# First attention's sums: who multiplies each group's row sums by the inverse denominators

**Trace summary.** The page is one execution under the profiler, slowest core; times in us unless marked ns, Lnnn a source line. Parts: engine busy times, 40 slices in busy tenths (PEclk is TensorE's granted clock), DMA queues, the critical chain, the costliest instruction groups (busy, mean ns, idle before and its releaser), DMA issues. The chain is left out here.

```text
span 6267.4 us, 77416 instructions
## 1 busy us (share of the span) xinstructions
PE 3780.5 (60%) x19710; PEld 2573.1 (41%) x19710; DVE 4077.6 (65%) x13750; ACT 2322.4 (37%) x6168; POOL 4285.1 (68%) x4026
## 2 busy tenths in 40 slices
PE   2777788888378878867674454476737467650000
PEld 1444455555155545545553444355535333330000
DVE  6999799999644444434443566566589677765443
ACT  0000477777411111113443455222235389970000
POOL 5777777777677767767774777477700288875777
PEclk9999899999656556555555555677878788985555
DMA  1111344333233333333453444233236445542221
GB/s 39 48 47 50 112 148 161 128 107 104 77 95 101 96 87 100 96 103 101 150 149 112 118 141 142 98 94 94 83 141 233 171 114 149 148 116 78 88 88 64
DMA packets 413625, 685.15 MB, mean 109 GB/s; under 512 B 283685, under 2 KB 290444, under 8 KB 407978
## 3 DMA queue, kind: packets, MB, share of 16 engines
q1 hardware_dynamic: 282410, 542.14, 24.4%
q0 software_dynamic: 130944, 140.05, 11.3%
HBM read 310.94 MB, written 373.78 MB: 109 GB/s over the span
## 5 line engine op out<-in xcount | busy, mean ns | idle before, releaser
L712 POOL DMA_INDIRECT G<-states,srcq x1568 | 1607.2, 1025 | 489.9 <-issue 476.5
L1787 PE MATMUL PS<-ident,HH 128*128 128x128 f32 x2357 | 532.0, 372 | 937.7 <-ACT AT L2062 278.8
L1351 DVE SCALAR_TENSOR_TENSOR R<-R,same,G 128x64 f32<-128x64 f32 x1568 | 448.5, 286 | 822.9 <-DMA G<-states,srcq 639.1
L1787 PEld LDWEIGHTS PS<-ident,HH 128*128 128x128 f32 x2357 | 373.6, 193 | 1048.7 <-issue 468.4
L2062 ACT COPY AT<-PS 128x512 f32<-128x512 f32 (+1 forms) x494 | 283.7, 580 | 1057.4 <-PE PS L1802 722.8
L1802 PEld LDWEIGHTS PS<-WD,AT 128*128 128x128 f32 x2358 | 500.0, 313 | 180.3 <-issue 179.9
L825 POOL DMA_INDIRECT out_nodes<-O,dstq x392 | 433.1, 1105 | 187.5 <-issue 123.3
L1802 PE MATMUL PS<-WD,AT 128*128 128x64 f32 x2358 | 554.6, 413 | 0.0
L712 POOL DMA_INDIRECT EE<-node_info,srcq x392 | 412.0, 1051 | 133.0 <-issue 133.0
L712 POOL DMA_INDIRECT G<-states,srci x392 | 418.6, 1068 | 119.4 <-issue 117.9
L712 POOL DMA_INDIRECT PG<-in_x,dsti x392 | 408.1, 1041 | 119.4 <-issue 118.5
(11 more groups left out here) (413 smaller groups left out, 9973.4 us busy)
## 6 DMA issues: line engine op xcount, KB each, us to landing
states<-O SPq DMA_DIRECT2D x70, 896.0 KB, 3.7
HH<-states SPq DMA_DIRECT2D x56, 896.0 KB
total<-R SPq DMA_DIRECT2D x56, 896.0 KB, 3.6
XB<-resid SPq DMA_DIRECT2D x42, 896.0 KB, 6.0
states<-HH SPq DMA_DIRECT2D x28, 896.0 KB
G<-states,srcq POOLq DMA_INDIRECT x1568, 2.5
resid<-XB SPq DMA_DIRECT2D x28, 896.0 KB, 6.8
xl_of_src<-O SPq DMA_DIRECT2D x14, 1792.0 KB, 6.8
```

The costliest lines, as they stand in the source:

```text
L712: return pool.indirect_dma_start(to, None, table_, bass.IndirectOffsetOnAxis(ap=idx, axis=0), bounds_check=bound, oob_is_err=False).then_i ...
L1351: row = dve.scalar_tensor_tensor(out=R[:, b, j * D:(j + 1) * D], in0=row_before, scalar=same[:, bass.ds(i * C + j, 1)], in1=G[:, b, j * D: ...
L1787: last = pe.transpose(PS[:, 4 + k, q * P:(q + 1) * P], HH[:, b, (g * G4 + q) * D2:(g * G4 + q + 1) * D2], ident[:])
```

**Timings so far.**

| what | before |
|---|---|
| time, median of 3 runs | 6272.16 us (6269.6 to 6279.62) |
| the profiled execution: its own time | 6269.06 us |
| the profiled execution: its span | 6267.4 us |
| VectorE busy in the span | 4077.6 us (65%) |
| GpSimd busy in the span | 4285.1 us (68%) |
| VectorE's first product of the stage starts at | 4602.94 us |
| the stage's 98 products with `Ec` start between | 4605.2 and 4943.4 us |

**Computes.**

```python
def gatv2(x, edge_index, Wl, bl, Wr, br, att, bias, H, C, concat):
    ...
    p = jnp.exp(e - m[dst])
    z = jax.ops.segment_sum(p, dst, num_segments=n)
    alpha = p / (z[dst] + 1e-16)
    out = jax.ops.segment_sum(xl[src] * alpha[:, :, None], dst, num_segments=n)
    ...
h = gatv2(x, edge_index, Wl1, bl1, Wr1, br1, att1, bias1, H1, C1, True)
h = jax.nn.elu(h)
out = gatv2(h, edge_index, Wl2, bl2, Wr2, br2, att2, bias2, H2, C2, False)
```

**Patch.** GpSimd gets a loop over the 98 groups that waits for the group's sums and writes `HH`; VectorE's own product is dropped. A new semaphore tells GpSimd that the last row of a group is done. GpSimd waits until the chunk two back is stored and its group transposed before it writes over it; VectorE waits until the same group two chunks back was multiplied before it writes over `R`.

```diff
+            for n in range(ALL):
+                i, g = divmod(n, GROUPS)
+                b, at = i % 2, slice(g * G4 * D2, (g + 1) * G4 * D2)
+                pool.wait_ge(s_summed, n + 1)
+                if i >= 2:
+                    if g == 0:
+                        pool.wait_ge(s_st[b], before["sum1", "st"] + 16 * (i // 2))
+                    pool.wait_ge(s_turned, before["sum1", "group"] + n - 2 * GROUPS + 1)
+                pool.tensor_tensor(head_rows(HH[:, b, at]), head_rows(R[:, b, at]), per_head(Ec, i * C + g * G4), ALU.mult).then_inc(s_ready, 1)
...
-                    if i >= 2:
-                        dve.wait_ge(s_st[b], before["sum1", "st"] + 16 * (i // 2))
-                at, first = slice(g * G4 * D2, (g + 1) * G4 * D2), i * C + g * G4
-                step(tt(head_rows(XL[b][:, at]), head_rows(XL[b][:, at]), per_head(Ea, first), ALU.mult))
+                if i >= 2:
+                    dve.wait_ge(s_ready, before["sum1", "ready"] + GROUPS * (i - 2) + g + 1)
+                at = slice(g * G4 * D2, (g + 1) * G4 * D2)
+                step(tt(head_rows(XL[b][:, at]), head_rows(XL[b][:, at]), per_head(Ea, i * C + g * G4), ALU.mult))
                 for j in range(g * G4, (g + 1) * G4):
                     row_before = R[:, b, (j - 1) * D2:j * D2] if j else R[:, 1 - b, (C - 1) * D2:]
-                    step(dve.scalar_tensor_tensor(out=R[:, b, j * D2:(j + 1) * D2], in0=row_before, scalar=same[:, i * C + j:i * C + j + 1],
-                                                        in1=XL[b][:, j * D2:(j + 1) * D2], op0=ALU.mult, op1=ALU.add))
+                    row = dve.scalar_tensor_tensor(out=R[:, b, j * D2:(j + 1) * D2], in0=row_before, scalar=same[:, i * C + j:i * C + j + 1],
+                                                   in1=XL[b][:, j * D2:(j + 1) * D2], op0=ALU.mult, op1=ALU.add)
+                    if j < (g + 1) * G4 - 1:
+                        step(row)
+                row.then_inc(s_summed, 1)
+                dve.wait_ge(s_summed, GROUPS * i + g + 1)
                 if g == GROUPS - 1:
                     dve.nop().then_inc(s_scan, 1)
-                tt(head_rows(HH[:, b, at]), head_rows(R[:, b, at]), per_head(Ec, first), ALU.mult).then_inc(s_ready, 1)
```

More of the change, by code:

```diff
@@ L239, in build_program @@
         s_left = sem("left_halves_copied")
+        s_summed = sem("group_rows_summed")
         s_rows = [sem("second_operands_stored0"), sem("second_operands_stored1")]
```

**Estimate beforehand.** VectorE was taken to bound the stage; 2.78 us of its work plus 1.1 to 1.3 of GpSimd's made about 3.95 us a group instead of 3.47, 98 x 0.48 = 47 us more, or 6319 us. Predicted: 6315 us, range 6203 to 6340.

**Outcome.** Slower: a run takes 0.54% more time than it did.

| | before | after |
|---|---|---|
| time, median | 6270.88 us (6265.85 to 6279.62, 4 runs) | 6305.82 us (6304.07 to 6308.17, 4 runs) |
| ratio to before | | 1.0054, 95% interval 1.0037 to 1.0072 |
| span of the profiled execution | 6267.4 us | 6302.4 us |
| first to last product with the exponentials (97 groups) | 4602.9 to 4941.1, 338.2 us | 4608.1 to 4971.1, 363.0 us |
| one group | 3.49 us | 3.74 us |

The kernel is 34.9 us slower. Of that, 24.8 us are in the changed stage itself, and 1.5 us in the way from its last group to VectorE's add in the stage behind it, the patch (20.0 us before, 21.5 after). The rest is taken up further down.

What follows compares the result with a forecast made beforehand.

Steps and rivals of the forecast that it cites:

- VectorE bounds the stage: In the changed stage, VectorE was taken as the limit, busy 94.47 of 100 us, with TensorE and ScalarE following it.
- A GpSimd product of about 1 us and its hand-over fit in the two groups until the elu: Between a group's sums and its elu two groups later, GpSimd's product and the hand-over should fit.
- The two engines hold each other off, so that a group costs the rest of VectorE's work plus all of GpSimd's product: In each group, SBUF reads exclude each other: 2.78 + 1.1 to 1.3, about 3.95 us; chance of slower 0.61.
- The cost: GpSimd's product in each group, estimated at 1.1 to 1.3 us, during which VectorE stands still.
- The gain: VectorE's dropped product with the denominators, 0.692 us a group, 98 x 0.692 = 68 us off VectorE.
- If they do not block each other, about 6205 us: Rival for the stage: GpSimd's 1.2 us hide behind VectorE's 2.8 a group, about 6205 us; chance of faster 0.32.

**Why the prediction was right, and which terms were off.**

The main cause of the slowdown is that GpSimd's product and VectorE's instructions exclude each other while they read SBUF, the on-chip memory of both: the product holds a VectorE instruction for 0.85 to 0.88 us in 96 of the 98 groups, which is more than the 0.69 us product that left VectorE. VectorE's untouched product with the exponentials went from 0.684 us to 1.56 in 82 of them. With GpSimd filling tiles for as long a time, reading nothing, the same hand-over gave 2.92 us a group instead of 3.74 and the kernel took 6211.8 us, 55 us less than before the change. Without the exclusion that would have been about the gain. The condition is two tiles in SBUF: with GpSimd's product kept and one operand of VectorE's elu (its instruction on ScalarE's two results) moved to PSUM, the other on-chip memory, GpSimd and the elu ran side by side, at 1.07 and 0.69 us, and a group took 3.25 us.

- "VectorE bounds the stage." Right: in the stretch from 4750 to 4850 us it is 94% busy before and 95% after, held time counted in, and TensorE and ScalarE wait for what VectorE and GpSimd make.
- "A GpSimd product of about 1 us and its hand-over fit in the two groups until the elu." Right: in the kernel after, the elu waits 3 us for ScalarE in the whole stage, and with the fills, which take as long as an undisturbed product, 7 us.
- "The two engines hold each other off, so that a group costs the rest of VectorE's work plus all of GpSimd's product." Right in sign and mechanism. The forecast was 47 us more in the stage at 3.95 us a group (with the middle of the estimated cost the sum gives 3.98 and 50 us); it grew by 25 us, at 3.74. The kernel grew by 34.9 us where 43 had been forecast (6315 against the 6272 then known). That the whole came nearer to its forecast than the stage did is luck: 8.6 us of the 34.9 lie where the code is the same. And 6305.8 lies in the range, but the range of 6203 to 6340 took in the outcome without any exclusion too, so that alone says little.
- Two terms of that sum were mis-sized, in opposite directions, so that the errors cancel in part, which is luck too. The cost: the estimate was 1.1 to 1.3 us for the product, all of it charged to VectorE. The product takes 1.07 us undisturbed, and VectorE is held for only 0.88 of it (0.82 by the difference to the fills; the holds in the trace sum to 85 us, 0.87 a group). The gain: 0.692 us was taken off, the duration of the dropped instruction. But before the change the next VectorE instruction, which did not depend on it, started 0.61 us after it, so the two overlapped by 0.08, and dropping it was worth 3.49 - 2.92 = 0.57 us a group with the new hand-over. In sum 0.82 - 0.57 = 0.25 us a group, and 97 of them make 24 us, of 24.8 by the unrounded times. From the traces of before and after alone, 85 us of holds less 97 x 0.61 = 59 us give 26. The overlap before the change, in the timeline:

```profile
4761.39 0.69 DVE L1529 TENSOR_TENSOR HH<-R,EE 128x512 f32<-128x512 f32 x1
4762.00 0.68 DVE L1535 SCALAR_TENSOR_TENSOR AT<-SX,AT 128x512 f32<-128x512 f32 x1
4762.60 0.68 DVE L1522 TENSOR_TENSOR G<-G,EE 128x512 f32<-128x512 f32 x1
```

- "If they do not block each other, about 6205 us." This was the other branch, and the run with fills in the product's place came near it: 6211.8 us.

The Trainium skill (SBUF — State Buffer, Who interferes with whom) says that a VectorE instruction with two SBUF inputs contends with a GpSimd instruction that reads SBUF, not with one that only writes it. Both halves are seen here: 0.88 us of hold with the product, none with the fills, and none for an elu that takes one operand from PSUM. The Trainium skill (SBUF — State Buffer, SBUF: two separate sides) has whichever of the two starts first keep the shared ports for the whole instruction. Here the measurement decides otherwise: a one-operand instruction of GpSimd of 1.49 us held VectorE for 0.4 us, and an elu that started 0.71 us behind it was not held at all.

What stays open: 34.9 us were measured and 26.3 are seen in the stage and directly behind it. The 8.6 us left lie in stretches whose code is the same: the stage began 5.2 us later than before, and the rest lies behind the patch. Over the six profiles the stage began anywhere between 4594.8 and 4608.1 us, and what follows the patch's add took from 1302.6 to 1317.2 us, with no order by what GpSimd did. The interval of the ratio, 23 to 45 us, holds both numbers. The cause is not known.

**What to carry to other kernels.**

Moving this product from VectorE to GpSimd took nothing off VectorE's time, because the VectorE instructions beside it read two SBUF tiles. As an estimate from the two GpSimd instructions measured here, both with 512 elements per partition, count about 0.4 us of VectorE's time for each operand that GpSimd reads, and compare that with the 0.6 us that the product cost on VectorE. No hold was seen where GpSimd only wrote, or where the VectorE instruction beside it had an operand in PSUM: with the elu's exponentials in PSUM, the same move made the kernel 20 us faster than before instead of 35 slower. And look for an instruction whose mean doubles with no edit to it, with minimum and median far apart (here 0.68 and 1.56 us): held time counts as busy, so the busy share of 95% does not show it.

**What was not expected of the hardware.**

- The hold does not go with the duration: GpSimd's `tensor_scalar` over 512 elements, which reads one operand, takes 1.49 us and holds VectorE 0.4; `tensor_tensor`, which reads two, takes 1.07 and holds it 0.88. That it goes with the operands read fits both, and rests on these two alone.
- The one-operand instruction of GpSimd was the slower one of the two, 1.49 us against 1.07.
- The exclusion acts both ways with the same rule, the first to come wins: a GpSimd product that came 0.05 us behind an elu took 1.58 us instead of 1.07.
